# Router rows turned by transposing transfers, and router, places and scatters one step later, in a fused GNN and expert kernel

## The edit

In the interleaved steps and the end step, TensorE no longer turns the router's rows. SyncE issues four transposing transfers for a group, from `rows` to `rows_t`, both in SBUF. Router, route, places and scatters of group n - 1, before in step n, now come in step n + 1, and so do two of the three recounts and the last one. GpSimd's order within a step is another: two of the four parts of a group are scattered before the low parts and two after them, and then come the adds of two tiles. The first six steps turn rows as before.

```diff
 # SyncE
+            def cross_rows(n):
+                sp.wait_ge(low_ready, (n + 1) * G)
+                sp.wait_ge(logits_ready, 2 * n)
+                for t in range(G):
+                    sp.dma_start_transpose(rows_t[:, t // 2, t % 2, :, :, :].rearrange("p a c n -> p (a c) n"),
+                                           rows16[:, n % ROWS, t, 0:2 * D]).then_inc(rows_crossed, 16)
...
                 if kind in ("tiles", "end"):
+                    cross_rows(n - 1)
                     for k in range(PER_STEP):
                         i, tile_par = early(n, par, k)
                         load_tile(i + 2, tile_par)
 # GpSimd
                 if kind == "tiles":
+                    scatter(n - 2, par, [0, 1])
                     low_parts(n - 1, 1 - par)
-                    if is_first(n, LEAD + 2):
-                        scatter(n - 2, par)
-                    else:
+                    scatter(n - 2, par, [2, 3])
+                    if not is_first(n, LEAD + 2):
                         i, tile_par = early(n, par, 0)
                         add(i - 1, 1 - tile_par)
-                    scatter(n - 1, 1 - par, range(G) if n + 1 < NG else [0, 1])
                     add(*early(n, par, 0))
                     return
                 if kind == "end":
                     low_parts(n - 1, 1 - par)
                     add(*early(n - 1, 1 - par, 1))
-                    scatter(n - 2, par, [2, 3])
+                    scatter(n - 2, par, [0])
                     add(*early(n, par, 0))
-                    scatter(n - 1, 1 - par, [0])
                     add(*early(n, par, 1))
 # ScalarE: the copy take_rows(n - 1, 0) is dropped from "tiles" and "end"
 # VectorE: its take_rows is dropped
                 elif kind == "tiles":
...
                     residual(n, par, range(0, 2))
                     if not first_of_kind:
                         inverse(n - 1, 1, std2_ready, norm2_ready)
+                        route(n - 2, par)
                     if n + 1 < NG:
                         statistics1(n + 1, 1 - par)
...
                     if n + 1 < NG:
                         inverse(n + 1, 0, std1_ready, norm1_ready)
-                    tile(*early(n, par, 0), before_y=lambda: take_rows(n - 1))
-                    route(n - 1, 1 - par)
+                    if not first_of_kind:
+                        places(n - 2, par)
+                    tile(*early(n, par, 0))
...
-                    tile(*early(n, par, 1), midway=lambda: places(n - 1, 1 - par))
+                    tile(*early(n, par, 1))
 # TensorE
             def router(n, half):
-                pe.wait_ge(rows_taken[half], n + 1)
+                if n < LEAD:
+                    pe.wait_ge(rows_taken[half], n + 1)
+                elif half == 0:
+                    pe.wait_ge(rows_crossed, 16 * G * (n - LEAD + 1))
...
-            def finish(n, par):
-                turn_rows(n, par, 0)
-                turn_rows(n, par, 1)
+            def finish(n):
                 router(n, 0)
                 router(n, 1)
...
                     def before_gnn(t):
                         if t == 0 and not is_first(n, LEAD + 2):
+                            finish(n - 2)
                             banks_free(a - 1)
...
                     gnn_products(n, par, before_gnn)
                     if is_first(n, LEAD + 2):
                         pe.wait_ge(tiles_ready, 1)
+                    else:
+                        picks_before(n - 2, par)
                     tile(a, a_par, w, (n + 1) * G)
-                    w = weights_of(b)
-                    pe.wait_ge(hid_ready, a * HC + 2)
-                    finish(n - 1, 1 - par)
-                    tile(b, b_par, w, midway=lambda: picks_before(n - 1, 1 - par))
+                    tile(b, b_par)
 # recounts, all engines
-                if n in COUNTED[1:]:
-                    recount(COUNTED.index(n))
+                if n - 1 in COUNTED[1:]:
+                    recount(COUNTED.index(n - 1))
```

More of the change, by code:

```diff
@@ L254, in build @@
         rows_turned = sem("rows_turned")
+        rows_crossed = sem("rows_crossed")
         rows_taken = [sem(f"rows_taken{i}") for i in range(2)]
@@ L308, in early, with tiles_after @@
             return (n - (LEAD + 1)) * PER_STEP + k, ((par - (LEAD + 1)) * PER_STEP + k) % 2
-        def tiles_after(engine, tile, after={}):
+        def tiles_after(engine, tile, after={}, first_tile=None):
             for i in range(INTERLEAVED, MID):
-                tile(i, i % 2)
+                if i == INTERLEAVED and first_tile is not None:
+                    first_tile(i, i % 2)
+                else:
+                    tile(i, i % 2)
                 if i in after:
@@ L341, in x_landed, with turn_bank @@
             return (x_loaded[n], 16) if n < 4 else (x_loaded[par], 16 * ((n - par) // 2))
-        def turn_bank(n, half):
-            return bank[LEAD_TURN[half] if n < LEAD else half]
+        def turn_bank(half):
+            return bank[LEAD_TURN[half]]
         def scattered_rows(engine, groups):
@@ L597, in _ @@
             phase1_steps(step, lambda: stored(COUNTED[0]), lambda times: stored(COUNTED[times]))
-            last_rows = {INTERLEAVED + t - 1: lambda t=t: scatter(NG - 1, (NG - 1) % 2, [t]) for t in range(1, G)}
+            last_rows = {INTERLEAVED + t - 1: lambda t=t: scatter(NG - 2, (NG - 2) % 2, [t]) for t in range(1, G)}
+            last_rows.update({INTERLEAVED + G - 1 + t: lambda t=t: scatter(NG - 1, (NG - 1) % 2, [t])
+                              for t in range(G)})
             tiles_after(pool, add, {**last_rows, MID - 1: lambda: stored(NG)})
@@ L666, in take_rows @@
                 nc.scalar.copy(rows_t[:, half, :, :, :, :].rearrange("p t a c n -> p (t a c n)"),
-                               turn_bank(n, half)[:, :].bitcast(F16)).then_inc(rows_taken[half], 1)
+                               turn_bank(half)[:, :].bitcast(F16)).then_inc(rows_taken[half], 1)
             def normalise2(n, par, tiles=range(G)):
@@ L758, in step @@
                         tile(*early(n, par, 0))
-                        take_rows(n - 1, 0)
                         tile(*early(n, par, 1))
@@ L862, in residual @@
                 stats_of(1, stats2_ready)
[L864 to L871, removed]
             def route(n, par):
@@ L1218, in step @@
                 if kind == "end":
-                    tile(*early(n, par, 0), before_y=lambda: take_rows(n - 1))
-                    route(n - 1, 1 - par)
-                    tile(*early(n, par, 1), midway=lambda: places(n - 1, 1 - par))
+                    tile(*early(n, par, 0), before_y=lambda: route(n - 2, par))
+                    tile(*early(n, par, 1), midway=lambda: places(n - 2, par),
+                         before_y=lambda: route(n - 1, 1 - par))
                 elif kind == "tiles":
@@ L1250, in _, with first_alone @@
             late_table()
-            tiles_after(dve, tile, {INTERLEAVED: lambda: located(MID, NT, coef, first[:, 0:1], half_tiles)})
+            def first_alone(i, par):
+                tile(i, par, midway=lambda: places(NG - 1, (NG - 1) % 2))
+            tiles_after(dve, tile, {INTERLEAVED: lambda: located(MID, NT, coef, first[:, 0:1], half_tiles)}, first_alone)
             scale_y(NT - 1, (NT - 1) % 2)
@@ L1294, in turn_rows @@
                 pe.wait_ge(low_ready, n * G + 2 * half + 2)
-                if 0 < n < LEAD:
+                if not is_first(n):
                     pe.wait_ge(rows_taken[half], n)
-                o = turn_bank(n, half)[:, :].bitcast(F16)
+                o = turn_bank(half)[:, :].bitcast(F16)
                 for t in range(2):
@@ L1391, in down, with tile @@
                 mm.then_inc(down_ready, 1)
-            def tile(i, par, w=None, h1_taken=None, midway=lambda: None):
+            def tile(i, par, w=None, h1_taken=None, midway=lambda: None, before_down=lambda: None):
                 if is_last(i):
@@ L1420, in tile @@
                     mm.then_inc(up_ready, 1)
+                before_down()
                 if not is_first(i) and not is_last(i):
                     down(i - 1, 1 - par)
-            def finish(n, par):
-                turn_rows(n, par, 0)
-                turn_rows(n, par, 1)
+            def finish(n):
                 router(n, 0)
@@ L1447, in step @@
                     b, b_par = early(n, par, 1)
-                    tile(a, a_par)
-                    w = weights_of(b)
-                    pe.wait_ge(hid_ready, a * HC + 2)
-                    finish(n - 1, 1 - par)
-                    tile(b, b_par, w, midway=lambda: picks_before(n - 1, 1 - par))
-                    counts(NG, len(ENDS) + 1)
+                    tile(a, a_par, before_down=lambda: finish(n - 2))
+                    tile(b, b_par, midway=lambda: picks_before(n - 2, par), before_down=lambda: finish(n - 1))
                 elif kind == "tiles":
@@ L1510, in _, with last_places @@
```

(6 more changed lines are left out.)

## The computation

```python
norm_adj = adj * rsqrt(deg)[:, None] * rsqrt(deg)[None, :]
x = x + einsum('nm,bmo->bno', norm_adj, layernorm(x) @ gnn_W) + gnn_b
xt = layernorm(x).reshape(-1, D)
logits = xt @ Wg + bg
top_vals, top_idx = top_k(logits, 2)
gate = zeros((T, E)).at[arange(T)[:, None], top_idx].add(softmax(top_vals))
y = sum over e of gate[:, e, None] * ((silu(xt @ W1[e]) * (xt @ W3[e])) @ W2[e])
out = x + y
```

## Baseline

| what | value |
|---|---|
| time, median of 3 runs | 808.77 us (806.75 to 809.05) |
| the profiled execution: time, span | 803.7 us, 801.9 us |
| busy share of TensorE, VectorE, ScalarE, GpSimd | 90%, 67%, 52%, 50% |
| mean granted clock of TensorE | 0.961 |
| stretch 268 to 294 us: TensorE busy, of 26.00 us | 25.25 us |
| from the first transpose of one step to that of the next (268.34, 293.72) | 25.4 us |
| VectorE, `route` (L876 to L903, 296.87 to 299.38) | 2.5 us |
| VectorE, `places` (L909 to L916, 301.00 to 301.90) | 0.9 us |
| VectorE, first residual to last inverse (281.43 to 288.35; idle 1.22 of it) | 6.9 us |
| VectorE, y and gate (279.15 to 280.16) | 1.0 us |
| GpSimd, the rest of `note` before the first scatter (idle) | 0.7 us |

### One profiled run, no edit

How to read it: one execution, slowest core, us unless ns; L and a number is a source line. 1 busy time by engine, 2 the same in 40 slices (tenths; PEclk the granted TensorE clock), 3 DMA queues, 4 the chain that set the end, 5 groups by cost and what they waited for, 6 DMA issues and landing times.

```text
span 801.9 us, 22611 instructions
## 1 busy us (share of the span) xinstructions
PE 718.7 (90%) x6559; PEld 619.7 (77%) x6561; DVE 537.8 (67%) x1946; ACT 415.3 (52%) x1007; POOL 403.7 (50%) x419
## 2 busy tenths in 40 slices
PE   4986455999999999999999999999999999999972
PEld 3875334788887887888788888888888888888962
DVE  4678896778777877687886656556565655656542
ACT  3767793566675766677524434343443434444431
POOL 2267342766676667566665534343443434343332
PEclk9998767899999999999999999999999999999997
DMA  8983152365554656354465555453535445353431
GB/s 283 373 323 109 65 134 74 119 125 128 149 134 96 134 127 140 85 109 102 82 122 129 112 93 75 62 80 57 81 55 78 67 66 75 57 77 56 66 48 20
DMA packets 146562, 87.52 MB, mean 109 GB/s; under 512 B 97585, under 2 KB 138162, under 8 KB 146482
## 3 DMA queue, kind: packets, MB, share of 16 engines
q1 hardware_dynamic: 120306, 50.54, 26.5%
q0 software_dynamic: 26176, 35.94, 24.4%
HBM read 21.88 MB, written 46.47 MB: 85 GB/s over the span
## 4 chain that ended last, share of the span: by engine, by line
DMA 25%; issue 16%; PE 11%; DVE 10%; POOL 4%; ACT 1%; POOLq 1%; DVEq 0%; ACTq 0%
DMA out_dram<-y,target 25%; PE bank L1416 6%; DVE y L1150 5%; POOL out_dram L562 3%; PE bank L1387 3%; PE bank L1288 1%; POOL routed L548 1%; DVE shared L1117 1%; DVE shared L1131 1%; PE bank L1271 1%; PE bank L1320 0%; ACT rows_t L666 0%; DVE stats L832 0%; POOL rows L520 0%; DVE h L851 0%
## 5 line engine op out<-in xcount | busy, mean ns | idle before, releaser
L1416 PE MATMUL bank<-xt,weights 128*128 128x256 f16 (+1 forms) x3408 | 383.1, 271 | 11.1 <-DVE weights L971 9.9
L1416 PEld LDWEIGHTS bank<-xt,weights 128*128 x3408 | 327.5, 98 | 54.3 <-issue 13.1
L562 POOL DMA_INDIRECT out_dram<-y,target x138 | 215.9, 1565 | 270.6 <-DVE y L1150 233.1
L637 ACT ACTIVATE silu<-bank,silu_scale 128x256 f32<-128x256 f32 (+1 forms) x284 | 131.9, 465 | 172.3 <-PE bank L1416 127.7
L1387 PE MATMUL bank<-weights,shared 128*128 x1656 | 192.9, 273 | 4.8 <-DVE shared L1117 1.8
L1387 PEld LDWEIGHTS bank<-weights,shared 128*128 128x128 f16 x1656 | 160.3, 98 | 27.6 <-issue 8.5
L627 ACT CAST shared<-shared 128x256 f16<-128x256 f32 (+1 forms) x284 | 111.8, 394 | 114.9 <-DVE shared L1131 114.6
L548 POOL DMA_INDIRECT routed<-rows,slot_index x128 | 128.4, 1003 | 57.5 <-issue 56.9
L1131 DVE SCALAR_TENSOR_TENSOR shared<-bank,up_scale,silu 128x256 f32<-128x256 f32 (+1 forms) x284 | 129.6, 473 | 22.4 <-ACT silu L637 20.2
L1117 DVE TENSOR_TENSOR shared<-shared 128x256 f16<-128x256 f32 (+1 forms) x284 | 132.9, 468 | 15.7 <-ACT shared L627 3.4
L1110 DVE CAST target<-staged 128x2 uint32<-128x2 int32 (+1 forms) x71 | 12.0, 169 | 136.0 <-DMA out_dram<-y,target 135.9
(11 more groups left out here) (166 smaller groups left out, 542.9 us busy)
## 6 DMA issues: line engine op xcount, KB each, us to landing
weights<-in_L_ffn_W_dram SPq DMA_DIRECT2D x24, 512.0 KB, 9.4
out_dram<-h SPq DMA_DIRECT2D x16, 512.0 KB, 3.7
xg<-in_x_dram SPq DMA_DIRECT2D x14, 512.0 KB, 5.3
out_dram<-y,target POOLq DMA_INDIRECT x138
routed<-pad_rows SPq DMA_DIRECT2D x8, 264.0 KB, 3.1
routed<-rows,slot_index POOLq DMA_INDIRECT x128, 2.5
xt<-routed SPq DMA_TRANSPOSE x71
xr<-routed SPq DMA_DIRECT2D x67, 8.0 KB
```

What stands on the lines that cost most here:

```text
L562: pool.indirect_dma_start(out, bass.IndirectOffsetOnAxis(ap=target[:, par, c:c + 1], axis=0), y[:, par, c, :], None, compute_op=ALU.add).t ...
L637: nc.scalar.activation(silu[:, hc % 2, 0:width(i)], bank[hc][:, 0:width(i)], ACT.Silu, scale=silu_scale[:, 0:1]).then_inc(silu_ready, 1)
L1416: mm = nc.tensor.matmul(bank[hc][:, side * TILE:side * TILE + width(i)], halves[:, bass.ds(w + ((2 * side + a) * PIECE + k * HID + hc * P) ...
```

## Timing with the edit

Change in run time: +5.5%.

| | before | after |
|---|---|---|
| time, median | 808.4 us (806.75 to 809.05) | 852.41 us (850.63 to 854.49) |
| ratio to before | 1 | 1.0549 (95% interval 1.0513 to 1.0584) |
| span of the profiled execution | 801.9 us | 852.3 us |
| mean granted clock of TensorE | 0.961 | 0.927 |
| stretch 165 to 400 us: TensorE busy, granted clock | 224.2 us, 0.99 | 195.6 us, 0.88 |

The change made the kernel 5.5% slower, 44 us.

What follows compares the result with a forecast made beforehand. The prediction took a loop of about 32 us through GpSimd's late adds and VectorE's target wait to bound the steps, in place of TensorE's 25.4 us: 808.8 + 53 + 8 - 10 = 860 us, range 832 to 882.

Steps and rivals of the forecast that it cites:

- GpSimd's new order delays the adds: GpSimd, interleaved steps: adds of the previous step's second tile stand behind all scatters' first half, low parts, scatters 2 and 3.
- The length of that loop: Per step, GpSimd and VectorE: places to targets 21.9 us, targets through places 10.6 us; about 32 us against 25.4 us.
- 53 for the loop: Interleaved steps: the loop of about 32 us against 25.4 us, over some eight steps after the first, adds 53 us.
- The two tables between steps: Between steps: the two tables now lie in the loop as well, some 4 us each, 8 us more.
- The transposing transfers themselves: Transfers turning the router's rows: expected to cost little, as a group is used one step after turning; no size given.
- The hole of 1.9 us per step on TensorE: TensorE's turning and wait for copies: 1.9 us removed per step, ten steps; with the closing step 22 us, giving 787 us.
- The closing step: TensorE's turning in the closing step: about 3 us removed, part of the 22 us.
- to take back 10 us: Taken off the predicted slowdown for steps that escape the loop and for the closing step: 10 us.
- The sum: Whole kernel: 808.8 + 53 + 8 - 10 = 860 us.

## Afterwards

### Why the forecast was right in direction, and where it missed

The main cause of the 44 us is that two chains close on themselves once per interleaved step, each about 30 us long, where the step had been 25.4 us with TensorE busy for nearly all of it. Without the transposing transfers the step was 29.4 us, with the adds earlier and the transfers kept 31.5 us. Both contain VectorE's `places`, GpSimd's first four scatters and its low parts. One then goes through the other four scatters and the adds of the previous step's tile b to VectorE's wait for their landing; the other goes through the transposing transfers to TensorE's router. With the adds put ahead of scatters 2 and 3 alone the kernel took 850.5 us, without the transfers alone 841.6 us, with both 811.4 us, against 852.4 us as changed and 807 to 809 us before. (The kernels without transfers route groups 5 to 15 by group 4's rows; the number of tiles, scatters and adds is the same.)

**GpSimd's new order delays the adds, and VectorE stalls on their landing.** This was forecast, and it holds. VectorE waited 1.8 us for landings between 165 and 400 us before and 43.4 us after. With the transfers left out this loop alone still held the kernel at 841.6 us. It is one of two loops, though; the forecast had only this one.

**The length of that loop, forecast as 32 us.** In the trace after: 0.8 us from places to the first scatter, 5.2 for four scatters, 2.6 for the low parts (3.1 in the sum), 5.1 for four more, 3.5 for the adds, 3.2 for their landing (4.3 in the sum), and 10.2 from the target to the end of places (10.6 in the sum, which counted 1.1 and 6.1 us where the rows before give 1.0 and, from 6.9 less 1.2 of idle, 5.7): 30.6 us. The landing was the largest of these errors; it took 2.7 to 3.2 us in eight steps after, and 4.1 to 4.3 us in the three steps before where VectorE waited for it and the low parts followed the adds on GpSimd. The same row of `note` comes 30.8 us apart after (189.23 to 343.46, five steps) and 25.5 us apart before (173.05 to 300.67, five steps). Between the first GNN products of steps 7 and 15, tables included, the kernel took 210.9 us before (148.35 to 359.20) and 249.6 us after (146.05 to 395.65): 39 us more, where the forecast had 53 for the loop and 8 for the tables.

**The two tables between steps, forecast as 8 us more.** This term was wrong. The step with the second table is 34.7 us after (343.46 to 378.14), 4.1 us longer than the steps beside it, and 29.1 us before (300.67 to 329.74), 3.5 us longer. The table had cost nearly as much before, so most of it cancels.

**"The transposing transfers themselves I expect to cost little: a group is used one step after it is turned."** This is the step that failed. A step's distance in the program was taken for a distance in time. In the step shown the transfers start when the low parts end, at 295.7 us, their issue takes 6.0 us on SyncE, and TensorE comes to the router at 299.7 us and goes on at 303.1. TensorE waited 27.6 us for them between 165 and 400 us, and they formed a loop as long as the forecast one. That their price did not add to the time in full is because the loops run side by side: taken away alone they gave 10.8 us, and 39 us (850.5 to 811.4) once the adds stood ahead of the second four scatters.

**The hole of 1.9 us per step on TensorE, with about 3 us in the closing step 22 us in all.** The transposes did go, but none of this reached the time. Even the best kernel here, with the transfers left out and the adds earlier, took 811.4 us, 0.35% above the kernel before beside it, and had steps of 26 us. GpSimd's work in a step of before is already about 22 us of 25.4: eight scatters 10.4, four adds 6.9, low parts 3.1 and the note 1.5. In that best kernel VectorE still waited 21.1 us for landings between 165 and 400 us, and 25.5 us with the transfers left out and the adds ahead of all scatters, against 1.8 us before: a chain through GpSimd still held the step in both. That it is GpSimd's order that keeps any such kernel from falling below 25 us is argued from these rows; no run here isolated it.

**The closing step, forecast as a gain.** About 3 us of its turning were to go, and it was one reason to take back 10 us. It became 8 us longer instead: from the first products of its first tile (without the wait ahead of them) to those of the tile behind the step it took 20.2 us before (384.57 to 404.75) and 28.5 us after (424.1 to 452.63). No GNN products stand ahead of its first tile, and that tile's rows are loaded by SyncE, whose queue now has the four transposing transfers first. TensorE waits 6.54 us for the rows and then runs these 48 products in 7.53 us, where they took 5.40 us before, without a wait. With the transfers left out this wait is gone. TensorE and SyncE of the kernel after:

```profile
430.63 7.53 PE L1428 MATMUL bank<-xt,weights 128*128 128x256 f16 x48 [6.54 <-DMA xt<-routed]
...
419.91 5.87 SPq L441 DMA_TRANSPOSE rows_t<-rows  x4
426.93 1.44 SPq L427 DMA_TRANSPOSE xt<-routed  x1
```

**The sum.** That 860 us came within 8 us of 852.4 us is in part luck. The two profiled executions are 50.4 us apart in span, and the forecast's sum had 51 us (53 and 8 less 10). Of the 50.4 us, 39 lie between steps 7 and 15, where the sum had 61; 14 lie behind the start of step 15, where the sum took time back; and up to step 7 the kernel after is 2 us ahead. The loop that was forecast, left alone, gave 841.6 us, 18 us less than the forecast.

One thing in the rows bears on the kernels with earlier adds. While GpSimd makes the low parts, VectorE's target cast of 128x2 takes 2.96 us instead of 0.17, ending at 295.7 us with them. In the kernel as changed the y behind this cast (295.65) is still ready before its adds (300.96), so it costs nothing there; with the adds ahead of scatters 2 and 3 and the transfers left out, GpSimd waits 1.65 us for that y.

```profile
292.78 2.96 DVE L1112 CAST target<-staged 128x2 uint32<-128x2 int32 x1
```

In the kernel with the low parts ahead of the scatters they had ended at 300.9 us, before the cast at 301.9 us, and it took 0.16 us. The Trainium skill, "SBUF — State Buffer", section "SBUF: two separate sides", says that some VectorE operations and GpSimd's take a common pair of ports as an exclusive lock for a whole instruction, and the loser stands still. The trace agrees in kind, but shows two lengths of the hold: in five of seven steps the cast took 2.96 or 2.97 us and ended with the fourth of the low parts, and in the two steps where the low parts had started first (200.01 before 200.25, 229.82 before 230.07) it took 0.63 and 0.64 us.

### What to carry to other kernels

When work moves to another step, follow each engine's fixed order once around the step and add up every closed chain, the ones through the new transfer too. A buffer used "one step later" is only late enough if its producer is not itself behind something from that step. Look also at what stands behind new transfers in the queue that issues them: here the row loads of the closing step cost TensorE 6.5 us. When the removal of one suspected wait moves nothing, remove it together with its rival before dropping it: here 1.9 and 10.8 us alone were 41 us together.

### What the runs showed of the hardware

- A transposing transfer of 128 x 512 float16 inside SBUF keeps SyncE's queue for 1.3 us (median of 44, 1.29 us), and four took 7.4 us from the first issue to TensorE's start behind them (295.73 to 303.10); in the eight steps where TensorE waited for them it was 7.2 to 9.2 us.
- Two indirect adds into DRAM landed 2.7 to 3.2 us behind the second one's end with these transfers beside them, and 2.2 to 2.4 us without the transfers (eight waits in each kernel). With the low parts ahead of the scatters the transfers are over before these adds, and they landed after 2.3 us.
- TensorE's stall costs again after it ends. TensorE was busy for 1.73 us between 298 and 303 us, with a pause of 3.4 us, and the granted clock between 303 and 308 us is 0.50, the lower level of 1.2 GHz, and the four float32 GNN products took 2.08 us against 1.13 us at the full clock. The busy time of L1297 grew from 77.5 to 93.3 us over the kernel, for the same 256 products. The Trainium skill, "TensorE: Matmul & The Clock Gate", section "What's actually happening", has the clock at either half or full level, by how busy the engine has lately been; the trace agrees, with 0.50 in this stretch and 1.00 between 284 and 298 us, when TensorE was busy for 13.34 us of 14.

The stretches of the kernel after that show it; columns are stretch, its length, busy time of TensorE, its weight loads, VectorE, ScalarE and GpSimd, granted clock, share of the DMA engines and GB/s.

```profile
284.00:298.00 14.00, 13.34 (x121) 11.48 (x119) 11.53 (x36) 8.98 (x23) 8.60 (x10) 1.00 0.51 128
...
303.00:308.00 5.00, 4.90 (x36) 3.76 (x37) 0.33 (x2) 0.63 (x2) 1.45 (x1) 0.50 0.95 133
```
